# Attention of a fused kernel: values as the stationary operand, rows divided on GpSimd, norm vectors applied in ScalarE's copies, and another order of the work within a turn

### What is the reference?

```python
def _L1_xattn_ref(x, tab_x, tab_g, tab_b, vid_g, vid_b, Wq, Wk, Wv, q_g, q_b, k_g, k_b, Wo, bo):
    HEADS, DHEAD = 12, 64              # INNER = 768
    scale = DHEAD ** (-0.5)
    kv_in = layernorm(tab_x, tab_g, tab_b)
    q = layernorm(layernorm(x, vid_g, vid_b) @ Wq, q_g, q_b)
    k = layernorm(kv_in @ Wk, k_g, k_b)
    v = kv_in @ Wv
    split = lambda t: t.reshape(t.shape[0], t.shape[1], HEADS, DHEAD).transpose(0, 2, 1, 3)
    q, k, v = (split(q) * scale, split(k), split(v))
    sim = jnp.einsum('bhid,bhjd->bhij', q, k)
    attn = jax.nn.softmax(sim, axis=-1)
    out = jnp.einsum('bhij,bhjd->bhid', attn, v)
    out = out.transpose(0, 2, 1, 3).reshape(x.shape[0], x.shape[1], INNER)
    return out @ Wo + bo
...
x = x + jnp.tanh(g_xattn[0]) * _L0_xattn_ref(ctx_1024, _layernorm(x, axis=-1))
x = x + jnp.tanh(g_ffn[0]) * _L0_ffn_ref(_layernorm(x, axis=-1), ...)
x = x + jnp.tanh(g_xattn[1]) * _L1_xattn_ref(_layernorm(x, axis=-1), ctx_1024, ...)
x = x + jnp.tanh(g_ffn[1]) * _L1_ffn_ref(_layernorm(x, axis=-1), ...)
return x
```

### What does the change do?

The two query norm vectors and the two row norm vectors are loaded with the column index on the partitions (6 or 2 numbers each) in place of copies for all rows. VectorE now only subtracts the mean and multiplies by the reciprocal deviation, in one pass, for the rows and for the queries; ScalarE multiplies by the vector and adds the other while it copies the transposed blocks, in one instruction for each 128 columns. The sum of the probabilities is a reduction on VectorE, and GpSimd multiplies the 128 x 924 probabilities by the reciprocals before they are transposed. In the values product the 64 columns of values are the stationary operand, and the result comes out transposed, two heads one above the other in the partitions, so that the transposition of the result is gone. The order of the stages within a turn is another on every engine, the lags go up to 8, and TensorE's turns are written out in place of a loop.

```diff
-    m.qg = m.late.take(P, INNER)
-    m.qb = m.late.take(P, INNER)
-    m.vg = m.late.take(P, D)
-    m.vb = m.late.take(P, D)
+    m.qg = m.late.take(P, PAIRS)
+    m.qb = m.late.take(P, PAIRS)
+    m.vg = m.late.take(P, KD)
+    m.vb = m.late.take(P, KD)
...
-                             (m.vb, a["L1_xattn_vid_b"]), (m.bo, a["L1_xattn_bo"])):
-                sp.dma_start(dst, bcast(src, P)).then_inc(m.ld_attn, 16)
+                             (m.vb, a["L1_xattn_vid_b"])):
+                sp.dma_start(dst, src.rearrange("(k p) -> p k", p=P), allow_slow_non_contiguous=True)\
+                  .then_inc(m.ld_attn, 16)
...
-    PVW = DH + 1
-
-    pv_ps = [m.bank(3)[:, 0, 0:6 * PVW].rearrange("p (h e) -> p h e", h=6),
-             m.bank(2)[:, 0, 0:6 * PVW].rearrange("p (h e) -> p h e", h=6)]
...
+            def scale_rows(t, p):
+                rows = prob[p].rearrange("p (h s) -> p h s", s=S)
+                wait(q["rden"], t + 1)
+                pool.tensor_tensor(rows, rows, rden.unsqueeze(2).to_broadcast([P, HEADS, S]), ALU.mult)\
+                    .then_inc(q["pn"], 1)
...
-            pipeline(pool, [(rstd, 0), (rstd_q, 2), (next_keys, 3), (rstd_y, 5)], TILES, HEAD)
+            pipeline(pool, [(rstd, 0), (rstd_q, 2), (scale_rows, 4), (next_keys, 3), (rstd_y, 6)], TILES, HEAD)
...
-                act.activation(hT, m.bank(6)[:, 0, 0:D], ACT.Copy).then_inc(q["hT"], 1)
+                for k in range(KD):
+                    cp = act.activation(hT[:, k * P:(k + 1) * P], m.bank(6)[:, 0, k * P:(k + 1) * P], ACT.Identity,
+                                        bias=m.vb[:, k:k + 1], scale=m.vg[:, k:k + 1])
+                cp.then_inc(q["hT"], 1)
...
-                act.activation(halves(qT[p]), t_ps, ACT.Copy).then_inc(q["qTc"], 1)
+                for i in range(PAIRS):
+                    cp = act.activation(qT[p][:, i * P:(i + 1) * P], t_ps[:, i // 3, i % 3 * P:(i % 3 + 1) * P],
+                                        ACT.Identity, bias=m.qb[:, i:i + 1], scale=m.qg[:, i:i + 1])
+                cp.then_inc(q["qTc"], 1)
...
-                wait(q["oT"], t + 1)
+                wait(q["PV"], t * 2 + 2)
...
-            pipeline(act, [(copy_x, 2), (copy_q, 3), (copy_y, 7), (copy_p(0), 4), (copy_o, 5), (copy_p(1), 4),
-                           (exponent, 3)], TILES, HEAD)
+            pipeline(act, [(copy_p(0), 5), (copy_p(1), 5), (copy_o, 5), (copy_x, 1), (copy_y, 7), (exponent, 3),
+                           (copy_q, 2)], TILES, HEAD)
...
-                wait(q["qg"], cap(t + 6))
-                wait(q["o"], cap(t + 3) * 2)
+                wait(q["qn"], cap(t + 7))
+                wait(q["o1"], cap(t + 2))
...
-                if isinstance(t, int):
-                    wait(q["qg"], t)
-                wait(q["o"], t * 2 - 4)
+                wait(q["qn"], t)
+                wait(q["o1"], t - 4)
+                wait(q["lg"], t - 6)
...
-                    wait(q["exp"], t + 1)
+                    wait(q["pn"], t + 1)
                     if not n:
-                        wait(q["hT"], cap(t + 3))
+                        wait(q["hT"], cap(t + 4))
...
-            def turn_o(t, p):
-                wait(q["o"], t * 2 + 2)
-                wait(q["qTc"], cap(t + 3))
-                for i in range(PAIRS):
-                    mm = pe.transpose(t_ps[:, i // 3, i % 3 * P:(i % 3 + 1) * P], o[p][:, i * P:(i + 1) * P],
-                                      m.ident)
-                mm.then_inc(q["oT"], 1)
...
-                wait(q["qg"], cap(t + 4))
+                wait(q["qn"], cap(t + 5))
+                wait(q["o1"], t)
+                wait(q["lg"], t - 2)
...
                     wait(q["PTc"], t * 2 + n + 1)
-                    wait(q["qg"], cap(t + 3))
-                    if n:
-                        wait(q["o1"], t)
-                        wait(q["lg"], t - 2)
+                    wait(q["qTc"], cap(t + 3))
+                    wait(q["oTc"], t)
                     for i in range(6):
-                        mm = pe.matmul(pv_ps[n][:, i, :], pT[:, 6 * n + i, :],
-                                       m.v[:, bass.ds(b, 1), 6 * n + i, :].rearrange("s b e -> s (b e)"),
-                                       start=True, stop=True)
+                        mm = pe.matmul(t_ps[i % 2 * DH:(i % 2 + 1) * DH, n, i // 2 * P:(i // 2 + 1) * P],
+                                       m.v[:, bass.ds(b, 1), 6 * n + i, 0:DH].rearrange("s b e -> s (b e)"),
+                                       pT[:, 6 * n + i, :], start=True, stop=True)
...
-            pipeline(pe, [(turn_y, 7), (turn_x, 2), (turn_q, 3), (query, 2), (turn_p(0), 4), (turn_o, 5), (scores, 3),
-                          (turn_p(1), 4), (logits, 7), (output, 5), (values(0), 4), (values(1), 4)],
-                     TILES, HEAD)
+            pipeline(pe, [(turn_p(0), 5), (query, 2), (turn_p(1), 5), (scores, 3), (values(0), 5), (values(1), 5),
+                          (turn_x, 1), (turn_y, 7), (logits, 8), (output, 6), (turn_q, 2)],
+                     TILES, TILES)
...
-                dve.scalar_tensor_tensor(h, work(t), mv[p][:, 0:1], m.vg, ALU.subtract, ALU.mult)\
-                   .then_inc(q["t1"], 1)
-                wait(q["t1"], t + 1)
-                dve.scalar_tensor_tensor(h, h, r[p], m.vb, ALU.mult, ALU.add).then_inc(q["h"], 1)
+                dve.tensor_scalar(h, work(t), mv[p][:, 0:1], r[p], ALU.subtract, ALU.mult).then_inc(q["h"], 1)
...
-                wait(q["mvq"], t + 1)
-                wait(q["qT"], t - 1)
-                dve.scalar_tensor_tensor(halves(qn[p]), q_ps, mvq[p][:, 0:1], halves(m.qg), ALU.subtract,
-                                         ALU.mult).then_inc(q["qg"], 1)
...
-                wait(q["qg"], t + 1)
-                dve.scalar_tensor_tensor(qn[p], qn[p], rq[p], m.qb, ALU.mult, ALU.add).then_inc(q["qn"], 1)
+                wait(q["qT"], t - 1)
+                dve.tensor_scalar(halves(qn[p]), q_ps, mvq[p][:, 0:1], rq[p], ALU.subtract, ALU.mult)\
+                   .then_inc(q["qn"], 1)
...
-            def average(t, p):
-
-                for n in range(2):
-                    wait(q["PV"], t * 2 + n + 1)
-                    wait(q["o"], t * 2 + n - 1)
-                    dve.reciprocal(rden[:, 6 * n:6 * n + 6], pv_ps[n][:, :, DH]).then_inc(q["rden"], 1)
-                    wait(q["rden"], t * 2 + n + 1)
-                    wait(q["oT"], t - 1)
-                    dve.tensor_tensor(o[p].rearrange("p (n h e) -> p n h e", n=2, e=DH)[:, n],
-                                      pv_ps[n][:, :, 0:DH],
-                                      rden[:, 6 * n:6 * n + 6].unsqueeze(2).to_broadcast([P, 6, DH]),
-                                      ALU.mult).then_inc(q["o"], 1)
+            def divide(t, p):
+
+                rows = prob[p].rearrange("p (h s) -> p h s", s=S)
+                wait(q["exp"], t + 1)
+                wait(q["rden"], t)
+                dve.tensor_reduce(total, rows, AX.X, ALU.add).then_inc(q["total"], 1)
+                wait(q["total"], t + 1)
+                wait(q["pn"], t)
+                dve.reciprocal(rden, total).then_inc(q["rden"], 1)
...
-            pipeline(dve, [(stats, 0), (norm_y, 6), (norm, 1), (query_stats, 2), (shift, 3), (query_norm, 2),
-                           (add_out, 5), (keep_logits, 7), (average, 4), (add_x, 5), (stats_y, 5)], TILES, HEAD)
+            pipeline(dve, [(stats, 0), (query_stats, 2), (norm, 1), (norm_y, 7), (query_norm, 2), (shift, 3), (divide, 4),
+                           (add_out, 6), (keep_logits, 8), (add_x, 6), (stats_y, 6)], TILES, HEAD)
```

More of the change, by code:

```diff
@@ L905, in _ @@
             for dst, src in ((m.qg, a["L1_xattn_q_g"]), (m.qb, a["L1_xattn_q_b"]), (m.vg, a["L1_xattn_vid_g"]),
-                             (m.vb, a["L1_xattn_vid_b"]), (m.bo, a["L1_xattn_bo"])):
-                sp.dma_start(dst, bcast(src, P)).then_inc(m.ld_attn, 16)
+                             (m.vb, a["L1_xattn_vid_b"])):
+                sp.dma_start(dst, src.rearrange("(k p) -> p k", p=P), allow_slow_non_contiguous=True)\
+                  .then_inc(m.ld_attn, 16)
+            sp.dma_start(m.bo, bcast(a["L1_xattn_bo"], P)).then_inc(m.ld_attn, 16)
         @block.gpsimd
@@ L1185, in attention @@
     h, hT = arena.take(P, D), arena.take(P, D)
-    qn, qT, prob, o, oT = pair(INNER), pair(INNER), pair(HEADS * S), pair(INNER), pair(INNER)
+    qn, qT, prob, oT = pair(INNER), pair(INNER), pair(HEADS * S), pair(INNER)
     pT = arena.take(S, HEADS * P).rearrange("s (h j) -> s h j", h=HEADS)
@@ L1202, in attention @@
     m.y_dram = nc.dram_tensor("y_dram", [TILES * P, D], F32, kind="Internal").ap()
-    stq, mvq, rq, top, rden = pair(12), pair(2), pair(1), arena.take(P, HEADS), arena.take(P, HEADS)
+    stq, mvq, rq = pair(12), pair(2), pair(1)
+    top, total, rden = (arena.take(P, HEADS) for _ in range(3))
     wq = m.wa.rearrange("p (k n) -> p k n", k=KD)
@@ L1207, in attention @@
     HEAD = 10
```

(22 more changed lines are left out.)

### What does the profiler show before the change?

One profiled execution on the slowest core, in us unless ns is written; L12 is line 12 of the kernel. 1 busy time (PEld: TensorE's weight loads), 2 busy tenths in 40 slices (PEclk: granted clock), 3 DMA queues, 4 the chain that ended last, 5 costly groups with the idle time before them and its releaser, 6 DMA issues. The chain is left out here.

```text
span 884.6 us, 14719 instructions
## 1 busy us (share of the span) xinstructions
PE 685.3 (77%) x4176; PEld 568.2 (64%) x4183; DVE 547.1 (62%) x1556; ACT 294.7 (33%) x513; POOL 311.7 (35%) x442
## 2 busy tenths in 40 slices
PE   3529953556565369999999995259999999999993
PEld 3414542223333248888888984159999999999992
DVE  4689988899998557777777744723333333333331
ACT  5675652577889323333333331000000000000000
POOL 5110000496789421222221101324444444444421
PEclk9958965566756589999999996579999999999997
DMA  6513203200000100000000003856666666666644
GB/s 215 140 20 52 46 15 129 84 1 1 0 1 1 41 10 7 19 26 19 19 24 19 19 25 128 281 174 176 184 186 184 183 185 184 185 181 177 180 121 112
DMA packets 62844, 83.01 MB, mean 94 GB/s; under 512 B 25945, under 2 KB 49705, under 8 KB 62601
## 3 DMA queue, kind: packets, MB, share of 16 engines
q1 hardware_dynamic: 52566, 65.89, 23.6%
q0 software_dynamic: 8448, 13.91, 8.0%
q10 hardware_dynamic: 1779, 2.60, 0.9%
HBM read 71.03 MB, written 13.46 MB: 96 GB/s over the span
## 5 line engine op out<-in xcount | busy, mean ns | idle before, releaser
L1930 PEld LDWEIGHTS banks<-arena,early 128*128 128x128 f32 x1248 | 147.0, 194 | 4.3 <-issue 2.5
L1930 PE MATMUL banks<-arena,early 128*128 128x128 f32 x1248 | 147.5, 277 | 1.9 <-DVE arena L1964 1.3
L1942 PE MATMUL banks<-late,arena 128*128 x624 | 141.3, 380 | 0.9 <-DVE arena L1972 0.9
L1942 PEld LDWEIGHTS banks<-late,arena 128*128 128x128 f32 x624 | 115.8, 191 | 15.1 <-issue 1.3
L1964 DVE TENSOR_TENSOR arena<-banks,arena 128x1024 f32<-128x1024 f32 x39 | 47.8, 1225 | 113.4 <-PE banks L1930 113.4
L1904 ACT ACTIVATE arena<-banks 128x256 f32<-128x256 f32 x39 | 14.9, 383 | 289.9 <-PE banks L1920 289.9
L1892 POOL DMA_INDIRECT sum_dram<-arena x39 | 62.0, 1591 | 27.9 <-POOL arena L1890 27.9
L1972 DVE TENSOR_TENSOR arena<-banks,keep 128x256 f32<-128x256 f32 x39 | 16.6, 425 | 70.1 <-PE banks L1942 70.1
L1883 POOL DMA_INDIRECT arena<-y_dram,arena x39 | 49.3, 1263 | 27.8 <-POOL arena L1881 27.8
L1298 POOL TENSOR_SCALAR keep<-keep 128x1 f32<-128x1 f32 x16 | 3.5, 218 | 130.3 <-DVE keep L1553 109.1
L1394 PE MATMUL banks<-late,arena 128*128 128x384 f32 x128 | 47.6, 518 | 1.2 <-DVE arena L1532 0.6
(11 more groups left out here) (296 smaller groups left out, 1380.8 us busy)
## 6 DMA issues: line engine op xcount, KB each, us to landing
early<-in_L_ffn_W_dram SPq DMA_DIRECT2D x39, 1024.0 KB, 6.7
late<-in_L_ffn_W_dram SPq DMA_DIRECT2D x8, 1024.0 KB, 11.8
sum_dram<-keep SPq DMA_DIRECT2D x17, 128.0 KB
keep<-in_x_dram SPq DMA_DIRECT2D x4, 512.0 KB, 10.2
arena<-in_L_ffn_w_dram POOLq DMA_DIRECT2D x2, 1024.0 KB, 7.3
y_dram<-keep SPq DMA_DIRECT2D x16, 128.0 KB, 1.7
out_dram<-sum_dram SPq DMA_DIRECT2D x4, 512.0 KB, 5.3
keep<-in_L_ffn_b_dram SPq DMA_DIRECT2D x1, 1024.0 KB, 4.9
```

What stands on the lines that cost most here:

```text
L1930: mm = pe.matmul(h_ps[:, j, :], w1[p][:, k, j * P:(j + 1) * P], xT[:, k * P:(k + 1) * P], start=(k == 0), stop=(k == KD - 1))
L1942: mm = pe.matmul(m.bank(5)[:, 0, 0:D], hT[p][:, k * P:(k + 1) * P], w2[:, bass.ds(of[2], 1), k, :].rearrange("p e d -> p (e d)"), start=(k ...
```

### What were the times without the change?

| what | us |
|---|---|
| median of 3 runs | 887.86 |
| the profiled execution, its span | 886.39, 884.6 |
| the attention stage in the trace | about 305 to 545 |
| between the starts of the scores of two tiles (420.80 and 434.39) | 13.6 |
| from 400 to 420: PE, VectorE, ScalarE, GpSimd busy | 20.00, 14.17, 6.22, 4.82 |
| granted TensorE clock from 340 to 520, and from 530 to 540 | 1.00, 0.66 |
| scaling of the two query vectors ahead of the first tile (L1475, L1476) | 1.24 and 0.92 |

### What did the forecast say?

TensorE set the pace at 13.6 us a tile; afterwards the ring, about 12.7 us, might. Gains of 11 us (steady turns) and 2 us (norm vectors), less about 1 us (drain), led to 876 us, between 867 and 887.

### What happened to the run time?

The edit hardly moved the run time (+0.25%).

The kernel after takes 889.86 us (median of 20 runs, 887.86 to 892.84), the kernel before 887.59 us in the same set (20 runs, 885.83 to 890.1): a ratio of 1.0025, 95% interval 1.0016 to 1.0034. It is a little slower, by 2.3 us. The profiled execution took 892.84 us, the highest of its 20, with a span of 891.1 us, so differences taken from this trace come out larger than those of the medians. Its attention stage runs from 306.48 (first work of GpSimd in the stage) to 550.68 (first load of the next stage), 244.2 us; before it ran from 304.52 to 545.06, 240.5 us.

What follows compares the result with a forecast made beforehand.

Steps and rivals of the forecast that it cites:

- shorter steady turns: Attention stage: a turn set by the ring is 0.9 us under today's; twelve steady turns give 11 us.
- norm vectors that are no longer scaled at full width: Query and row norm vectors: no longer scaling them at full width was to give 2 us.
- 1 us lost in the drain: End of the attention stage: one more lag was to cost about 1 us.
- the ring: Attention stage: chain from query product through VectorE and GpSimd to the next query product, about 12.7 us with hand-overs.
- GpSimd's multiplication: Link before the probabilities' transposition: 924 columns were to take 2.1 us, by the 2359 ns for 1024.
- TensorE's own work: Attention stage: was to fall from 13.6 us a tile to 11.5 to 12.5 us.
- normalization: VectorE's step between the query product and the maximum: was to take about 1.0 us.
- the way to the slower side: Steady turns: longer multiplication or hand-overs, TensorE idle 1 to 2 us, lower clock; 14.5 us a turn, about 898 us; slower 0.15.
- swapped values product: Values product on TensorE: half as many columns to load was to take 0.2 to 1.2 us less a tile.

### Why was the prediction wrong?

The forecast was 876 us, 11.9 us less than before, with three terms: 11 us from shorter steady turns, 2 us from norm vectors that are no longer scaled at full width, 1 us lost in the drain. Measured were 889.86 us against 887.59, ratio 1.0025.

**The main cause.** The change did make the steady turns shorter, but the pipeline's two ends gave more than that back. The step that failed is the sum: it counted the ring's gain in steady turns alone, with no term for what the ring does while the pipeline fills, and 1 us for the drain. In the traces ten steady turns gained 7.1 us (132.1 to 125.1 us), the fill lost 4.5 (60.3 to 64.8) and the drain 6.2 (48.2 to 54.3). Two places in the order of the work made most of this loss. First, the sum and reciprocal of a tile's probabilities (the division) stood last on VectorE's chain that starts with a query product, and the transposition of the rows that GpSimd multiplies by them stood ahead of the next query product on TensorE. With nothing but the division moved ahead of the query statistics, and GpSimd's multiplication ahead of the query's power, the same work took 872.2 us, some 18 less: fill 55.3, ten turns 114.5 us. Second, the additional lag left the last output product on TensorE behind the transposition of rows that wait for the output before it. With that one turn alone reordered, the last output first, the kernel took 885.5 us, some 4 less, and the drain 47.4 us.

**Right: TensorE's work falls and the ring takes over.** The forecast gave TensorE's own work as 11.5 to 12.5 us a tile. It expected the pace to be set by a ring, the chain from one tile's query product over VectorE's normalization and division and GpSimd's multiplication to the next query product, at 12.7 us. The ten turns took 12.5 us each on average (125.06 / 10), TensorE waited in every one of them for GpSimd's multiplication, 10.9 us in all, and with the division moved, and no such wait, a turn took 11.45 us.

**Wrong in size: the steady gain.** It was reckoned as 0.9 us over twelve turns. The turn of before was taken as 13.6 us from one pair of tiles; the ten turns took 13.2 on average (132.12 / 10), and ten turns ran steadily, not twelve. 0.7 us over ten turns is the 7.1 us measured. Single terms of the ring missed in both directions: GpSimd's multiplication took 1.73 us where 2.1 had been scaled from a dense one, and normalization 1.08 where 1.0 was expected.

**Missing: the fill.** No term stood for the ring in it. The ring closes with tile 0, when TensorE has little else to do: it waited 4.6 us for the first multiplied rows and 3.2 for the second, the granted clock fell behind these gaps (0.62 and 0.66 in the mean over the query products of tiles 3 and 4), and these took 4.36 and 4.10 us in place of 2.75. With TensorE multiplying constants in those two gaps the fill was 3.0 us shorter and the kernel took 887.7 us. The rest is the ring: with the division moved the fill was 9.5 us shorter. The forecast had named this idling with a lower clock, but as the way to the slower side, in every steady turn and at 14.5 us each; there the waits of 0.8 to 1.4 us left the clock at 1.00.

**Mis-sized: the drain.** "One more lag costs about 1 us" had no row behind it, and the drain lost 6.2. Of this, 4.8 us lie between the last values product and the last output product, where the additional lag put the output product of the tile before and, ahead of the last one, rows that wait 3.1 us for it. That the last output then ran at the lower clock (5.47 us) cost nothing against the kernel before (5.42). Put ahead of the rows that wait, the last product ran 0.72 us behind the one before it, at full clock (2.83).

**Mis-sized: the scaling of the norm vectors.** The two operations took 1.24 and 0.92 us one after the other on 768 columns, and 0.85 and 0.78 us overlapping on 6 columns. The first query product came 0.8 us earlier in the stage (5.3 us after its start in place of 6.1), not 2, and of this nothing was left at that of tile 2.

No run separates the gain of the swapped values product from that of the dropped transposition: together with the rest they bring TensorE from 13.2 to 11.45 us a turn once it doesn't wait.

### What carries over to other kernels?

A software pipeline's sum has three parts, and each is read from the trace in its own window: fill, steady turns, drain; a gain counted in steady turns can be lost again at the ends. When work moves to another engine, follow the chain from TensorE's long product round to its next one and ask of each link whether it needs the link above or only stands below it in its engine's list: here one such link, moved together with the one behind it, was worth 18 us. An additional lag is priced by walking through its turn in the drain in TensorE's order, and a stage that waits for the tile before should not stand ahead of one that is ready.

### What did the runs show of the hardware?

GpSimd's work and VectorE's held each other up. In the kernel after, the addition to x (two inputs from SBUF, 128 x 256) took 1265 and 1626 ns in its two forms in the ten middle turns, where GpSimd multiplied beside it, and 484 ns in both with the division moved ahead, where the two no longer meet (kernel after first). GpSimd's copy of the keys took 657 and 671 ns in the same turns and 570 and 568 with the division moved; its multiplication, which began first, took 1.73 us in both.

```profile
L1537 DVE SCALAR_TENSOR_TENSOR keep<-keep 128x256 f32<-128x256 f32 x6 | 7.6, 1265 | 0.0
L1537 DVE SCALAR_TENSOR_TENSOR keep<-keep 128x256 f32 x4 | 6.5, 1626 | 0.3
```
```profile
L1537 DVE SCALAR_TENSOR_TENSOR keep<-keep 128x256 f32<-128x256 f32 x6 | 2.9, 484 | 0.0
...
L1537 DVE SCALAR_TENSOR_TENSOR keep<-keep 128x256 f32 x4 | 1.9, 484 | 0.3
```

In one turn it began at 418.80, GpSimd ended at 420.10 (418.37 and 1.73) and it at 420.39; in all ten turns it ended 0.3 us behind GpSimd. The Trainium skill's page "SBUF — State Buffer", section "SBUF: two separate sides", says that a VectorE operation with two SBUF inputs and a GpSimd operation that reads SBUF lock each other out for the whole operation; the trace agrees. The scaling of 6 columns took 0.85 us from 306.52 on, beside a GpSimd memset that ended at 307.35; that the memset held it up is not shown.

A copy by ScalarE with a scale and a bias per partition, cut into six instructions, took longer than one plain copy of all columns: six of 128 columns took 2.20 us (460 ns each, overlapping), one plain copy of 768 columns 0.81 us. The Trainium skill's page "ScalarE: Activation LUTs", section "What ACT_TABLE_LOAD costs", gives 186 ns and 0.833 ns a column, and 93 ns for each operand per partition; an estimate from it is 479 ns for one of the six, near the 460 measured. These copies didn't set the turn: they were as long in the variant whose turn took 11.45 us.

With the 64 columns of values stationary and two heads in the two halves of the partitions, the 24 matmuls that the profile counts for a tile took 1.53 us, where they took 2.79 with 128 columns to load: a gain of 1.26 us, where 0.2 to 1.2 was forecast. GpSimd's multiplication with a broadcast operand took 1.88 ns a column (1733 / 924), the dense one 2.30 (2359 / 1024).
